# 128 gathered rows a chunk, and one-hots for four chunks in one operation, in a four-layer graph network

### What does this kernel compute?

```python
# x: (625, 512), src and dst: (20000,), edge_attr: (20000, 64), W_e: (64, 512)
msg = relu(x[src] + edge_attr @ W_e + b_e)
aggr = segment_sum(msg, dst, num_segments=625)
h = (1.0 + eps) * x + aggr
h = silu(bn(h @ W1 + b1, g1, beta1))
h = silu(bn(h @ W2 + b2, g2, beta2))
```

### Which lines change?

The gather of each chunk takes 128 rows in place of 125: the spare partitions of the index tile are set to zero once, so that the three spare rows are row 0 of the table, which nothing reads. The one-hots of each chunk's own tile are made for four chunks in one VectorE operation, into eight slots; those of a second tile are still made one by one, into four further slots. TensorE waits for one-hots by their place in the new order.

```diff
+HOTS = 12
...
+SLOTS = []
+for c, t in VISITS:
+    alone = t != c // TC
+    SLOTS.append(STEP + sum(s >= STEP for s in SLOTS) % (HOTS - STEP) if alone else c % STEP)
+FREED_BY = [max([c for (c, t), s in zip(VISITS[:v], SLOTS) if s == SLOTS[v]], default=None) for v in range(len(VISITS))]
+HOT_ORDER = []
+for c in range(CH):
+    HOT_ORDER += [v for v in VISITS_OF[c] if SLOTS[v] >= STEP]
+    if c % BATCH == 0:
+        HOT_ORDER += [v for v, (cv, t) in enumerate(VISITS) if cv // BATCH == c // BATCH and SLOTS[v] < STEP]
...
-HOTS = 8
...
+            step(v.memset(src_i[96:P, :], 0))
             v.tensor_copy(src_i[0:T, :], cols[:, SRC, :])
...
-                g.tensor_copy(src_now[0:T, half, :], src_i[0:T, ds(step * STEP, STEP)]).then_inc(src_taken, 1)
+                g.tensor_copy(src_now[:, half, :], src_i[:, ds(step * STEP, STEP)]).then_inc(src_taken, 1)
...
-                g.indirect_dma_start(out=x_src[0:T, j, :], out_offset=None, in_=xb_rows,
+                g.indirect_dma_start(out=x_src[:, j, :], out_offset=None, in_=xb_rows,
                                      in_offset=bass.IndirectOffsetOnAxis(
-                                         ap=src_now[0:T, half, j:j + 1], axis=0)
+                                         ap=src_now[:, half, j:j + 1], axis=0)
                                      ).then_inc(src_in[j], 16)
...
-                    pe.wait_ge(hot_ready, v + 1)
+                    pe.wait_ge(hot_ready, HOT_ORDER.index(v) + 1)
...
-                    mm = sum_messages(j, v % HOTS, 4 + t % 2, v == TILE_VISITS[t][0], v == TILE_VISITS[t][-1])
+                    mm = sum_messages(j, SLOTS[v], 4 + t % 2, v == TILE_VISITS[t][0], v == TILE_VISITS[t][-1])
...
             def hots(c):
+                own = c // TC
                 for n in VISITS_OF[c]:
-                    t = VISITS[n][1]
-                    if n >= HOTS:
-                        dve.wait_ge(agg_psum, done(VISITS[n - HOTS][0]))
-                    v.tensor_scalar(hot_dst2[0:T, n % HOTS, 0:T], node_f[0:T, t * T:(t + 1) * T], dst_c[0:T, c:c + 1], None,
-                                    ALU.is_equal).then_inc(hot_ready, 1)
+                    if SLOTS[n] >= STEP:
+                        if FREED_BY[n] is not None:
+                            dve.wait_ge(agg_psum, done(FREED_BY[n]))
+                        t = VISITS[n][1]
+                        v.tensor_scalar(hot_dst2[0:T, SLOTS[n], 0:T], node_f[0:T, t * T:(t + 1) * T], dst_c[0:T, c:c + 1],
+                                        None, ALU.is_equal).then_inc(hot_ready, 1)
+                if c % BATCH == 0:
+                    if c >= STEP:
+                        dve.wait_ge(agg_psum, done(c - STEP + BATCH - 1))
+                    at = c % STEP
+                    v.tensor_tensor(hot_dst2[0:T, at:at + BATCH, 0:T],
+                                    node_f[0:T, own * T:(own + 1) * T].unsqueeze(1).broadcast_to([T, BATCH, T]),
+                                    dst_c[0:T, c:c + BATCH].unsqueeze(2).broadcast_to([T, BATCH, T]),
+                                    ALU.is_equal).then_inc(hot_ready, BATCH)
```

More of the change, by code:

```diff
@@ L231, in program @@
         hot_dst2 = place("hot_dst2", [P, HOTS, P], FR, arena_at + 12800)
+        assert 12800 + HOTS * P <= 14500
         agg = view(arena, 14500, [NT, D], T)
```

### What does the profiler show before the change?

How to read it: one execution, slowest core, us unless ns; L and a number is a source line. 1 busy time by engine, 2 the same in 40 slices (tenths; PEclk the granted TensorE clock), 3 DMA queues, 4 the chain that set the end, 5 groups by cost and what they waited for, 6 DMA issues and landing times.

```text
span 1637.7 us, 19614 instructions
## 1 busy us (share of the span) xinstructions
PE 1387.3 (85%) x6308; PEld 958.7 (59%) x6308; DVE 767.5 (47%) x1556; ACT 565.1 (35%) x1203; POOL 227.3 (14%) x204
## 2 busy tenths in 40 slices
PE   4677799999999997549899988829999789999493
PEld 3566678788878885325455446626456564565351
DVE  4778533534353436438888882131233312332604
ACT  2355522322232221026555552322055320554110
POOL 0100000000000000057777761000000000000000
PEclk9899989999999999659999999959999989999797
DMA  3000001010111003156666660040200000100000
GB/s 103 28 1 1 1 32 65 32 64 32 64 35 60 32 32 117 51 138 176 174 174 172 177 172 1 0 134 0 87 29 1 1 0 26 76 0 0 0 0 31
DMA packets 70661, 95.11 MB, mean 58 GB/s; under 512 B 50344, under 2 KB 50472, under 8 KB 66885
## 3 DMA queue, kind: packets, MB, share of 16 engines
q1 hardware_dynamic: 34085, 52.35, 9.8%
q0 software_dynamic: 36512, 41.92, 9.5%
HBM read 91.51 MB, written 2.56 MB: 57 GB/s over the span
## 4 chain that ended last, share of the span: by engine, by line
PE 63%; DVE 11%; DMA 8%; issue 7%; ACT 6%; POOL 3%; POOLq 0%; SPq 0%; DVEq 0%; ACTq 0%; PEldq 0%
PE PS L499 14%; PE PS L643 11%; DMA arena<-x_plus_b_e,src_now 5%; PE PS L1493 4%; PE PS L1504 4%; PE PS L1539 4%; PE PS L1518 4%; POOL arena L1119 3%; PE PS L542 3%; PE PS L1527 2%; PE PS L1248 2%; PE PS L1570 2%; PE PS L1577 2%; PE PS L1238 2%; PE PS L611 2%
## 5 line engine op out<-in xcount | busy, mean ns | idle before, releaser
L1119 POOL DMA_INDIRECT arena<-x_plus_b_e,src_now x163 | 202.1, 1240 | 65.8 <-issue 39.7
L542 PE MATMUL PS<-keyed,hot_src 125*128 125x286 bf16 (+21 forms) x1215 | 111.2, 248 | 38.0 <-DVE hot_src L888 19.6
L499 PE MATMUL PS<-mat_hi,x_hi 128*125 128x512 f32 x340 | 137.3, 404 | 7.1 <-DVE mat_lo L796 4.3
L499 PE MATMUL PS<-mat_lo,x_hi 128*125 128x512 f32 x340 | 136.2, 401 | 0.0
L817 DVE TENSOR_TENSOR h_tmp<-PS,b_row 125x512 f32<-125x512 f32 x80 | 55.3, 692 | 171.8 <-PE PS L499 171.7
L499 PE MATMUL PS<-mat_hi,x_lo 128*125 128x512 f32 x340 | 135.7, 399 | 0.0
L1328 DVE TENSOR_TENSOR arena<-PS,arena 125x512 f32<-125x512 f32 x163 | 112.5, 690 | 47.1 <-PE PS L1165 20.1
L1687 DVE CUSTOM_DVE_ANT_0 arena<-PS,pairs 125x625 f32<-125x625 f32 x80 | 64.7, 808 | 143.7 <-PE PS L1518 143.3
L1603 ACT ACTIVATE arena<-arena 125x625 f32<-125x625 f32 x80 | 65.4, 817 | 180.5 <-DVE arena L1691 180.5
L542 PEld LDWEIGHTS PS<-keyed,hot_src 125*128 125x128 bf16 x1215 | 90.3, 99 | 59.0 <-DVE hot_src L888 24.1
L1178 PE MATMUL PS<-arena,hot_dst 125*125 125x512 f32 x184 | 99.0, 631 | 7.6 <-DVE hot_dst L1343 7.6
(11 more groups left out here) (192 smaller groups left out, 2435.8 us busy)
## 6 DMA issues: line engine op xcount, KB each, us to landing
xT<-in_L_W_rel SPq DMA_DIRECT2D x16, 1024.0 KB, 5.0
annex<-in_L_W SPq DMA_DIRECT2D x4, 2048.0 KB, 9.8
xT<-in_edge_attr SPq DMA_DIRECT2D x83, 62.5 KB
b_row<-in_L_b_rel SPq DMA_DIRECT2D x16, 250.0 KB
arena<-x_plus_b_e,src_now POOLq DMA_INDIRECT x163, 5.8
xN<-in_x SPq DMA_DIRECT2D x2, 1250.0 KB
annex<-in_L_Wq SPq DMA_DIRECT2D x2, 1024.0 KB
annex<-in_L_Wk SPq DMA_DIRECT2D x2, 1024.0 KB
```

What stands on the lines that cost most here:

```text
L499: mm = nc.tensor.matmul(PS[0:T, bank, :], a[:, at:at + T], b[:, k, :], start=(k == 0 and n == 0), stop=(k == KD - 1 and n == 2))
L542: mm = nc.tensor.matmul(PS[:, use % BANKS, (a - lo) * COEF:(z - lo) * COEF], hot_src[:, c % RING, st, :], keyed[:, c % RING, a - base:z - ...
L1119: g.indirect_dma_start(out=x_src[0:T, j, :], out_offset=None, in_=xb_rows, in_offset=bass.IndirectOffsetOnAxis(ap=src_now[0:T, half, j:j + ...
```

### What were the times without the change?

| | |
|---|---|
| time, median of 3 (range) | 1635.73 us (1631.57 to 1636.05) |
| the profiled execution: its own time, its span | 1639.53 us, 1637.7 us |
| busy share of the span: TensorE, VectorE, ScalarE, GpSimd | 85%, 47%, 35%, 14% |
| layer 2's edge loop, first gather to last gather | 707.09 to 977.04 us |
| gathers: count, mean GpSimd time | 163, 1240 ns |
| one-hot operations of the edge loop from 640 to 960 us: count, mean VectorE time | 172, 346 ns |
| granted TensorE clock from 760 to 960 us | 1.00 of full |

### What did the forecast say?

GpSimd was taken to pace layer 2's edge loop at 1.645 us a chunk, until TensorE takes over at 1.52 us. 1635.7 - 20 (loop) - 1 (last landing) gave about 1615 us, range 1594 to 1641 us.

### Faster or slower?

New time over old: 0.9836, so faster.

The kernel took 1609.04 us (median of 4, 1602.68 to 1610.63) where the kernel before took 1635.49 us (median of 4, 1631.57 to 1636.05) in the same comparison: a ratio of 0.9836, 95% interval [0.9806, 0.9867]. The profiled execution took 1610.63 us, its span is 1608.8 us.

A forecast was written before the change was run, and what follows sets the result against it.

The forecast's parts named there:

- GpSimd sets the pace in layer 2's edge loop: Layer 2's edge loop: eight gathers and an index copy on GpSimd take 13.16 us, 1.645 us a chunk, 268 us for 163.
- Each copy was said to cost about 1.2 us more: GpSimd in layer 2's edge loop: each index copy adds about 1.2 us to gathers of 1.21 us with 0.30 us gaps.
- 128 rows are prepared and landed faster than 125: Layer 2's gathers: 128 rows prepared faster by an unstated amount; landing, 5.8 us for 125 rows, some 2 us shorter.
- a more even division over DMA engines: Layer 2's gathers: rows split over the largest engine count up to 16 dividing them, 5 for 125, 16 for 128.
- The rival: Layer 2's gathers: GpSimd's time grows with rows, 0.03 us each, about 5 us over 163, giving 1641 us; slower: 0.16.
- The ceiling: Layer 2's edge loop: gain ends where TensorE takes over at 1.52 us a chunk, saving 0.12 us times 163, 20 us.
- busy time may overstate a need: TensorE in layer 2's edge loop: its modelled 37 of 40 us busy may overstate its need, so more gain is possible.
- gains nothing: Layer 2's edge loop: while GpSimd paces it, batching the one-hots alone gains nothing.
- a saving of 0.1 us a chunk for VectorE: Layer 2's edge loop: one batched one-hot of about 0.7 us replaces four VectorE operations of 0.28 us, some 0.1 us a chunk.
- The 1 to 2 us behind the last gather: End of layer 2's edge loop: a landing some 2 us shorter saves about 1 to 2 us once.

### Why was the prediction right, and where a step was not?

I had forecast 1615 us, 1594 to 1641, and measured were 1609.0 us.

- That GpSimd sets the pace in layer 2's edge loop was right. Between two copies of indices its gathers followed each other at 1.51 us, and TensorE was busy 37 of 40 us and VectorE 34. Each copy was said to cost about 1.2 us more; 1.2 us is the whole gap at a copy, 0.9 us more than the usual 0.30 us, and the 13.16 us for eight chunks, read directly, stand. Making only the gather quicker took the whole kernel from 1635.6 to 1604.7 us; the batched one-hots alone left it at 1639.7 us.
- That 128 rows are prepared and landed faster than 125 was right, and it is the main cause of the measured time: GpSimd's time of one gather fell from 1.21 to 0.95 us and the landing from 5.8 to 3.8 us. The reason given, a more even division over DMA engines, was tested with two other counts. 126 rows took 1.00 us a gather and 1610.8 us for the kernel; 127 rows, a prime, took 2.55 us a gather and 1866.5 us, close to the 1870 us that was forecast for it on the assumption that the rows go in equal shares, in as many as divide their count, up to 16. So it is the divisors of the count and not its size that matter. The packets show the shares: each gather has 5 packets with a single row for 125 rows, 14 for 126 and 1 for 127, one for each share with an odd number of rows. The traces do not name the engine of a packet. That GpSimd's time follows the rows of one share is read from the four counts. The Trainium skill, "DMA: Bandwidth & Descriptors", section "Why a DMA increments its semaphore by 16 and not by 1", gives 16 engines for 128 rows, 14 for 126, 5 for 125 and 1 for 127; the measured order agrees with it in all four, and the packets agree for 126, 125 and 127.
- The rival, that three more rows cost 3/125 of GpSimd's time and make 1641 us, fell: the time of a gather sank by a fifth.
- The ceiling, TensorE at 1.52 us a chunk for a saving of 20 us, came out as 1.52 us and 21 us, but not for the reason given. TensorE alone needs about 1.45 us: that is the pace with the 128-row gather and single one-hots. The prediction itself warned that busy time may overstate a need. From 760 to 920 us TensorE's own work was 93% of the chain of waits there (what each piece of work waited for, followed back) and 64% of it in the changed kernel, where VectorE's work fills most of the difference. That the pace came out at 1.52 us is in part luck: too long a need of TensorE stood against a batched one-hot that was expected to cost nothing.
- The step that failed is that the batched one-hot alone "gains nothing" while GpSimd paces the loop, and is otherwise a saving of 0.1 us a chunk for VectorE. The operation took 0.67 us as estimated, but with 125-row gathers the kernel became 0.28% slower [0.09%, 0.47%], and its gathers took 1263 in place of 1240 ns on average. 11 gathers that began during a batched one-hot were longer by nearly all that was left of it, 3.0 us in total. The forecast counted VectorE's time alone and not what the operation's two inputs in SBUF do to GpSimd. With 128-row gathers the median is 4.4 us above that of the gather alone, though the intervals overlap. There GpSimd no longer sets the pace, and a lump of 0.67 us stands ahead of a message for which ScalarE and TensorE wait. Putting it behind the message gave a median of 1604.7 us against 1609.0 us, and 148.3 in place of 151.3 us for 100 chunks, against 146.0 us with single one-hots. This leans to the place in the order as a part of the cost and does not settle it.
- The 1 to 2 us behind the last gather did not come. Before, the last gather began 7.4 us before the loop's end; after the change 11.0 us (947.91 and 958.91 us), since GpSimd runs ahead and the last chunks wait for TensorE. The shorter landing paid at the other end: the first message began 6.2 us after the first gather before and 4.2 us after the change, and 16.7 us with 127 rows. A shorter landing is worth something only while somebody waits for it.
- The loop gained some 4 us more than the two paces make (about 21 us). 2.0 us of it are the landing of the first gather. The rest is no more than a count that can be off by one chunk leaves open. The clock rose sooner in the changed kernel: from 720 to 730 us the granted clock was still 0.50, the lower level of 1.2 GHz, before, with TensorE busy 7.7 of 10 us; after the change TensorE was busy 9.9 us and the clock was 0.81 on average. But with 125 rows and batched one-hots it was 0.81 too, so the sooner rise is not shown to come from the gather.

### What carries over to other kernels?

When GpSimd issues one gather after another, look at what one gather holds it and at the gaps in between, not at its busy share of the span. Give a gather a count of rows that divides evenly over many engines, even at the price of spare rows: here 128 beat 125 by 0.26 us a gather, and 127, in its one run, made the kernel 231 us longer than it was with 125. An operation that saves VectorE busy time can still cost time, by the gathers that begin while it runs or perhaps by where it stands, so a second change that "can't hurt" should be run alone.

### What was not expected of the hardware?

- The number of packets grows with the size of a share and not with the bytes: 13,040 packets for 163 gathers of 128 rows (80 each), 36,512 for 125 rows (224 each) and 169,520 for 127 rows (1,040 each), for 42 to 44 MB each time. The sizes in the traces say what the rest is. With 128 rows a gather has 64 packets of 4 KB and 16 of 4 bytes. With 125 rows it has 65 packets of data, 132 of 8 bytes and 27 of 4 bytes; with 127 rows 64 of data, 945 of 8 bytes and 31 of 4 bytes. The counts fit 11 and 15 further shares without rows, each filled up to as many packets as a share with rows. What the small packets are for is not shown.
- The division by shares is not quite a straight line: between shares of 8 and 127 rows one row costs 13 ns of GpSimd, by which 9 rows would take 0.96 us and 25 rows 1.18 us; measured were 1.00 and 1.21 us.
- With 127 rows the core's DMA engines moved 99 GB/s at a DMA share of about 0.6 in the loop, and with 128 rows 195 GB/s at about 0.7. With 127 rows the packets of 8 bytes took 2349 of the 4392 us of packet time in the gathers' queue, so a busy share does not show that data moves.
- A gather that begins while VectorE works on two inputs in SBUF lasts longer by what is left of that operation, less 0.10 to 0.14 us, in 292 cases of these traces; where such an operation began only during the gather, 11 of 586 gathers were longer than usual.
